# Attention heads by pairs of key groups, with a quarter of the second exponentials kept in PSUM

## The edit

The 68 groups are taken in 34 pairs ("duos"), each with two of four score banks. Per pair ScalarE does one exponential of 1,024 columns into `p_hi`, one of 768 columns into `prob`, and one of the last 256 columns in place, in PSUM. GpSimd subtracts the 768 columns and VectorE the 256, with PSUM as its first operand (in the last pair 256 and 768). `p_hi` and `p_lo` have three slots and `prob` two; value products run two pairs behind the scores. Maxima of later heads are spread over the pairs by `maxima_in` and use banks 6 and 7, and `pmax` holds two heads. The shift is one reduction with `negate=True`; the constant 2^11 factor is dropped, and the mask row has 1/64 instead of 0 at valid keys, so the maxima carry a constant offset that the shift takes over. A head's output is made in four steps, spread over pairs, each with one PSUM operand. Loops are unrolled, and `keep_clock`, which multiplies into a spare bank, is called in some more places.

```diff
-P_SLOTS = 4
...
+NG = HEADS * NPAIR
+DUOS = NG // 2
+PV_RING = 3
+PROB_RING = 2
+PV_LAG = 2
+WIDE = 2 * 2 * T
+POOL_LO = 3 * T
+POOL_LAST = T
+VALID = 1.0 / 64.0
 LATE = 4
-LAG = 3
...
-        bank = [stack.enter_context(nc.psum_tensor(f"bank{i}", [P, 512], F32))[:] for i in range(8)]
+        psum = stack.enter_context(nc.psum_tensor("banks", [P, 8 * 512], F32))
+        bank = [psum[:, i * 512:(i + 1) * 512] for i in range(8)]
...
-        pmax = v(take(H2 * NPAIR), "p (a n) -> p a n", a=H2)
+        pmax = v(take(H2 * 2 * NPAIR), "p (a n) -> p a n", a=H2)
...
-        prob = v(take_p(P_SLOTS * 512), "p (s n) -> p s n", s=P_SLOTS)
-        p_hi = v(take_p(P_SLOTS * 512, F16), "p (s n) -> p s n", s=P_SLOTS)
-        p_lo = v(take_p(P_SLOTS * 512, F16), "p (s n) -> p s n", s=P_SLOTS)
+        prob = v(take_p(PROB_RING * POOL_LO), "p (s n) -> p s n", s=PROB_RING)
+        p_hi = v(take_p(PV_RING * WIDE, F16), "p (s n) -> p s n", s=PV_RING)
+        p_lo = v(take_p(PV_RING * WIDE, F16), "p (s n) -> p s n", s=PV_RING)
...
+        def pool_part(k):
+            return POOL_LAST if k == DUOS - 1 else POOL_LO
+        def duo_of(h):
+            return h * NPAIR // 2
+        def maxima_in(k):
+            return {1: (21, 22), 2: (23, 24), 3: (25, 26, 27)}.get(k, range(2 * k + 20, min(2 * k + 22, NG)))
...
-            pool.memset(q_max[:, :, :, DH:DH + 1], 0.0)
+            pool.memset(q_max[:, :, :, DH:DH + 1], -BIG * VALID)
...
-            pool.memset(mask16, 0.0)
+            pool.memset(mask16, VALID)
...
+            def prob_low(k):
+                pool.wait_ge(sem("exp_done"), k + 1)
+                if k >= PV_RING:
+                    pool.wait_ge(sem("pv_done"), 2 * (k - PV_RING + 1))
+                n = pool_part(k)
+                pool.tensor_tensor(p_lo[:, k % PV_RING, 0:n], prob[:, k % PROB_RING, 0:n],
+                                   p_hi[:, k % PV_RING, 0:n], ALU.subtract).then_inc(sem("plo0_done"), 1)
+            for k in range(DUOS):
+                prob_low(k)
...
-            def exp_group(n, s):
-                act.wait_ge(sem("s_done"), n + 1)
...
+            def exp_duo(k):
+                both = psum[:, (k % 2) * WIDE:(k % 2 + 1) * WIDE]
+                n = pool_part(k)
+                act.wait_ge(sem("s_done"), k + 1)
+                if k >= PV_RING:
+                    act.wait_ge(sem("pv_done"), 2 * (k - PV_RING + 1))
+                act.activation(p_hi[:, k % PV_RING], both, ACT.Exp, scale=1.0 / (RANGE * RANGE)
+                               ).then_inc(sem("exp_high"), 1)
+                if k >= PROB_RING:
+                    act.wait_ge(sem("plo0_done"), k - PROB_RING + 1)
+                act.activation(prob[:, k % PROB_RING, 0:n], both[:, 0:n], ACT.Exp,
+                               scale=1.0 / (RANGE * RANGE)
+                               ).then_inc(sem("exp_done"), 1)
+                act.wait_ge(sem("exp_high"), k + 1)
+                act.activation(both[:, n:], both[:, n:], ACT.Exp, scale=1.0 / (RANGE * RANGE)
+                               ).then_inc(sem("exp_kept"), 1)
+            for k in range(DUOS):
+                exp_duo(k)
...
-                    link(dve.tensor_scalar(mask16[0:NCTX // P], mask8, BIG, -BIG, ALU.mult, ALU.add), "mask16_done")
+                    link(dve.tensor_scalar(mask16[0:NCTX // P], mask8, BIG + VALID, -BIG, ALU.mult, ALU.add), "mask16_done")
...
+            def next_max(n):
+                group_max(n, n % (2 * NPAIR), 6, n % 2)
             def head_shift(h):
 
                 dve.wait_ge(sem("max_done"), NPAIR * (h + 1))
-                link(dve.tensor_reduce(shift, pmax, AX.X, ALU.max))
-                link(dve.tensor_scalar(q_exp[:, :, h, DH], shift, -1.0, P_SCALE_LOG * RANGE * RANGE,
-                                       ALU.mult, ALU.add), "shift_done")
+                at = h % 2 * NPAIR
+                link(dve.tensor_reduce(q_exp[:, :, h, DH], pmax[:, :, at:at + NPAIR], AX.X, ALU.max, negate=True),
+                     "shift_done")
 
             def head_queries(h):
                 dve.wait_ge(sem("qe_mm"), h + 1)
-                link(dve.tensor_copy(qT_exp[0:KR, h], bank[6].bitcast(F16)[0:KR, 0:T]), "qe_done")
...
+                link(dve.tensor_copy(qT_exp[0:KR, h], bank[4 + h % 2].bitcast(F16)[0:KR, 0:T]), "qe_done")
+            def prob_low(k):
+                dve.wait_ge(sem("exp_kept"), k + 1)
+                if k >= PV_RING:
+                    dve.wait_ge(sem("pv_done"), 2 * (k - PV_RING + 1))
+                n = pool_part(k)
+                kept = slice(k % 2 * WIDE + n, (k % 2 + 1) * WIDE)
+                dve.tensor_tensor(p_lo[:, k % PV_RING, n:], psum[:, kept], p_hi[:, k % PV_RING, n:],
+                                  ALU.subtract).then_inc(sem("plo1_done"), 1)
+            def head_output(h, step):
                 acc = v(bank[4 + h % 2][:, 0:2 * VD], "p (a d) -> p a d", a=2)
-                both_parts = two(v32[:, 0, 0, 0:2 * DH])
-                dve.tensor_copy(both_parts, acc[:, :, VL:VL + DH])
-                link(dve.reciprocal(rden, acc[:, :, V1]))
-                link(dve.tensor_tensor(both_parts, acc[:, :, 0:DH], both_parts, ALU.add))
-                for a in range(2):
-                    link(dve.scalar_tensor_tensor(o_sb[:, a, h * DH:(h + 1) * DH], both_parts[:, a], rden[:, a:a + 1],
-                                                  bw[:, C + h * DH:C + (h + 1) * DH], ALU.mult, ALU.add), "o_done")
+                both_parts = two(oT[:, 0, 0:2 * DH])
+                a = step % 2
+                if step == 0:
+                    dve.wait_ge(sem("pv_done"), NPAIR * (h + 1))
+                    link(dve.reciprocal(rden, acc[:, :, V1]))
+                if step < 2:
+                    ins = dve.scalar_tensor_tensor(both_parts[:, a], acc[:, a, VL:VL + DH], rden[:, a:a + 1],
+                                                   bw[:, C + h * DH:C + (h + 1) * DH], ALU.mult, ALU.add)
+                    if a:
+                        link(ins)
+                else:
+                    link(dve.scalar_tensor_tensor(o_sb[:, a, h * DH:(h + 1) * DH], acc[:, a, 0:DH], rden[:, a:a + 1],
+                                                  both_parts[:, a], ALU.mult, ALU.add), "o_done")
 
             head_shift(0)
             head_queries(0)
-            for h in range(HEADS):
-                def head_group(i, k):
...
+            for n in range(NPAIR, NPAIR + 4):
+                next_max(n)
+            for k in range(1, DUOS):
+                prob_low(k - 1)
+                for h in range(1, HEADS):
+                    if k == duo_of(h) - 1:
+                        head_queries(h)
+                for n in maxima_in(k):
+                    next_max(n)
+                for h in range(1, HEADS):
+                    if k == duo_of(h) - 2:
+                        head_shift(h)
+                    step = k - (duo_of(h) + PV_LAG + 1)
+                    if 0 <= step < 4:
+                        head_output(h - 1, step)
+            prob_low(DUOS - 1)
+            for step in range(4):
+                head_output(HEADS - 1, step)
 
...
             for g in range(last - 3, last + 1):
+                keep_clock({last - 2: 11, last - 1: 18}.get(g, 0), bank[1])
                 turn_keys(g, g % 2)
                 first_scores(g - 3, (g - 3) % 2)
             for g in range(last - 2, last + 1):
+                keep_clock(3, bank[1])
                 first_scores(g, g % 2)
 
-            def scores(h, i, n, s):
...
+            def scores(k):
+                if k >= 2:
+                    pe.wait_ge(sem("exp_done"), k - 1)
+                    pe.wait_ge(sem("plo1_done"), k - 1)
+                for j in range(2):
+                    h, i = divmod(2 * k + j, NPAIR)
+                    if i == 0 or k == 0:
+                        pe.wait_ge(sem("qe_done"), h + 1)
+                    into = bank[2 * (k % 2) + j]
+                    for t in range(2):
+                        at = slice(i * PAIR + t * P, i * PAIR + (t + 1) * P)
+                        pe.matmul(into[:, t * T:(t + 1) * T], keyA[:, h, at], qT_exp[:, h], start=True, stop=False)
+                        ins = pe.matmul(into[:, t * T:(t + 1) * T], keyB[:, h, at], qT_hh[:, h],
+                                        start=False, stop=True)
                 ins.then_inc(sem("s_done"), 1)
 
-            def weighted_values(h, i, n, s, first=False, last=False):
...
+            def next_scores(n):
+                max_scores(n // NPAIR, n % NPAIR, n, 6, n % 2)
+            def weighted_values(k):
+                s = k % PV_RING
+                for j in range(2):
+                    h, i = divmod(2 * k + j, NPAIR)
+                    if i == 0 and h >= 2:
+                        pe.wait_ge(sem("o_done"), 2 * (h - 1))
+                    for t in range(2):
+                        values = val16[:, 2 * i + t, h]
+                        for a in range(2):
```

(106 more changed lines are left out.)

## The computation

```python
xn, ln = layernorm(ctx), layernorm(layernorm(x))
q = ln @ Wq.T
k, v = split(concat([xn @ Wkv.T, ln @ Wlkv.T]))            # 4096 context keys and 256 latent ones
qn = rmsnorm(q, qn_g) * DIM_HEAD ** (-0.5)                  # 4 heads of 64
kn = rmsnorm(k, kn_g)
attn = jnp.einsum('bhid,bhjd->bhij', qn, kn)
attn = jnp.where(full_mask[:, None, None, :], attn, -jnp.finfo(attn.dtype).max)
attn = jax.nn.softmax(attn, axis=-1)
out = jnp.einsum('bhij,bhjd->bhid', attn, v)                # the heads stage ends here
x = x + out @ Wo.T + bo
x = x + delta(layernorm(x)); x = x + mlp(layernorm(x))      # triangular solve of 256 tokens, then an MLP
out = x + weight * expert(layernorm(x))                     # top-1 of 8 experts, 256 -> 1024 -> 256
```

## Baseline

| quantity | before |
|---|---|
| time, median of 3 runs (lowest to highest) | 305.89 us (301.57 to 307.4) |
| the profiled execution: its time, its span | 303.21 us, 301.4 us |
| mean granted TensorE clock, full speed is 1 | 0.972 |
| busy, share of the span: PE, DVE, ACT, POOL | 86%, 64%, 53%, 46% |
| first scores of the stage (L1392) start, last start | 105.3 us, 180.5 us |
| last value products (L1404) start | 183.6 us |
| ACT L650, 136 exponentials of 512 columns, mean | 621 ns |
| POOL L481, 68 subtractions of 256 columns, mean | 763 ns |
| DVE L876, 68 row maxima from PSUM, mean | 683 ns |

### One profiled run, no edit

One profiled execution on the slowest core, in us unless ns is written; L12 is line 12 of the kernel. 1 busy time (PEld: TensorE's weight loads), 2 busy tenths in 40 slices (PEclk: granted clock), 3 DMA queues, 4 the chain that ended last, 5 costly groups with the idle time before them and its releaser, 6 DMA issues.

```text
span 301.4 us, 6406 instructions
## 1 busy us (share of the span) xinstructions
PE 259.0 (86%) x2093; PEld 194.6 (65%) x2093; DVE 193.2 (64%) x528; ACT 161.1 (53%) x345; POOL 138.7 (46%) x172
## 2 busy tenths in 40 slices
PE   1999799999993699889888896899786799999985
PEld 0578687877882389678787674678664554555652
DVE  2638676777779889999998653666544746522102
ACT  1153777888887689789787992121001314332311
POOL 2856677787788367566655782352011500000000
PEclk9999799999999789999999998899999979999999
DMA  7934224434514940180450804991000001366611
GB/s 202 337 99 111 58 68 124 138 93 119 139 36 123 393 183 3 23 275 3 135 163 2 276 22 129 381 411 77 0 0 2 0 0 12 130 198 227 233 42 35
DMA packets 30368, 37.70 MB, mean 125 GB/s; under 512 B 2244, under 2 KB 26436, under 8 KB 30212
## 3 DMA queue, kind: packets, MB, share of 16 engines
q1 hardware_dynamic: 28736, 34.87, 35.7%
q10 hardware_dynamic: 1608, 2.51, 2.7%
HBM read 35.38 MB, written 0.26 MB: 118 GB/s over the span
## 4 chain that ended last, share of the span: by engine, by line
PE 38%; DVE 26%; issue 7%; POOL 7%; ACT 5%; DVEq 1%; POOLq 0%; ACTq 0%
PE bank L1257 8%; PE bank L1634 6%; PE bank L1595 5%; DVE S L876 4%; PE bank L1392 3%; PE bank L1404 3%; DVE S L981 3%; PE bank L1393 3%; PE bank L1341 3%; POOL S L443 2%; POOL S L438 2%; PE bank L1406 2%; POOL R L449 1%; DVE small L865 1%; ACT S L650 1%
## 5 line engine op out<-in xcount | busy, mean ns | idle before, releaser
L1257 PE MATMUL bank<-S 96*128 96x256 f32 (+4 forms) x368 | 86.3, 388 | 5.0 <-DVE S L1030 1.8
L1257 PEld LDWEIGHTS bank<-S 96*128 96x128 f32 (+2 forms) x368 | 67.7, 190 | 18.7 <-ACT S L533 4.4
L650 ACT ACTIVATE S<-bank 128x512 f16<-128x512 f32 (+1 forms) x136 | 68.5, 621 | 10.7 <-PE bank L1393 10.5
L481 POOL TENSOR_TENSOR S<-S 128x256 f16<-128x256 f32 x68 | 51.8, 763 | 29.2 <-ACT S L650 18.3
L876 DVE TENSOR_REDUCE S<-bank 128x2 f32<-128x512 f32 (+1 forms) x68 | 46.2, 683 | 1.6 <-PE bank L1341 0.9
L981 DVE TENSOR_TENSOR S<-S 128x256 f16<-128x256 f32 x68 | 32.1, 475 | 8.4 <-PE bank L1406 4.4
L1392 PE MATMUL bank<-S,R 128*128 128x256 f16 x136 | 34.3, 279 | 1.6 <-ACT S L650 1.1
L1393 PE MATMUL bank<-S,R 128*128 128x256 f16 x136 | 34.1, 277 | 0.0
L1404 PE MATMUL bank<-R,S 128*128 128x129 f16 x272 | 32.5, 220 | 1.2 <-POOL S L481 0.9
L1406 PE MATMUL bank<-R,S 128*128 128x65 f16 x272 | 30.7, 192 | 0.0
L1341 PE MATMUL bank<-R,S 128*128 128x256 f16 (+1 forms) x136 | 27.3, 285 | 2.9 <-DVE S L876 2.5
(11 more groups left out here) (209 smaller groups left out, 412.2 us busy)
## 6 DMA issues: line engine op xcount, KB each, us to landing
R<-in_wo_dram SPq DMA_DIRECT2D x11, 1024.0 KB, 5.8
R<-in_wi_dram SPq DMA_DIRECT2D x6, 1024.0 KB, 12.6
wi_res<-in_wi_dram SPq DMA_DIRECT2D x5, 1024.0 KB, 7.5
S<-in_ctx_dram SPq DMA_DIRECT2D x16, 192.0 KB, 2.7
S<-in_ctxT_dram SPq DMA_DIRECT2D x16, 192.0 KB, 2.7
R<-R SPq DMA_DIRECT2D x13, 128.0 KB
rowv<-in_rows_dram ACTq DMA_DIRECT2D x1, 1280.5 KB, 9.8
S<-in_gates_dram SPq DMA_DIRECT2D x1, 768.0 KB, 4.6
```

What stands on the lines that cost most here:

```text
L481: pool.tensor_tensor(p_lo[:, s, 0:T], prob[:, s, 0:T], p_hi[:, s, 0:T], ALU.subtract).then_inc(sem("plo0_done"), 1)
L650: ins = act.activation(dst[:, s], bank[s % 2], ACT.Exp, scale=1.0 / (RANGE * RANGE))
L1257: ins = pe.matmul(dst, lhsT[k], rhs[k], start=k == 0, stop=k == n - 1)
```

## Timing with the edit

Change in run time: -3.1%.

| quantity | before | after |
|---|---|---|
| time, median (lowest to highest) | 305.86 us (301.57 to 307.4) | 294.75 us (294.4 to 295.76) |
| the profiled execution: its time, its span | 303.21 us, 301.4 us | 294.6 us, 292.8 us |
| busy, share of the span: PE, DVE, ACT, POOL | 86%, 64%, 53%, 46% | 89%, 60%, 54%, 48% |
| first scores start, last value product starts | 105.32, 183.68 us | 104.94, 176.15 us |
| second residual sum (first DVE work that needs the whole projection) starts | 189.99 us | 180.86 us |

The ratio of the times is 0.969, with a 95% interval of 0.965 to 0.973: 3.1% faster. The stage from the first scores to the last value product fell from 78.4 to 71.2 us, 7.2 us of the 8.6 us by which the spans differ; from the last value product to the second residual sum another 1.6 us went (6.3 to 4.7). The rest of the program is the same length within half a microsecond.

A forecast was written before the change was run, and what follows sets the result against it. TensorE was to become the limit, with little slack from score banks. The stage, 56 + 13 + 4.5 = 73.5 us, is 5 less; with clock products and a shorter last output, 8 less than 305.9: 298 us, range 291.5 to 304.5.

The forecast's parts named there:

- TensorE at 2.02 us a pair of key groups: Heads stage: a pair of groups costs TensorE the same 2.02 us as before, and TensorE becomes the limit.
- 2.15 us assumed for 26 pairs: Heads stage, pairs with maxima: score banks coming free late leave little slack, so 2.15 us each, 56 us together.
- The sum: Whole kernel: stage 73.5 us, 5 less, plus clock and last-output gains; 8 us less than 305.9.
- the 1 to 2 us for the clock at the start: Start of the heads, slow clock of 0.70: extra products that keep the clock return 1 to 2 us.
- The last head at 1.9 us a pair: Last head, without maxima, at ScalarE's pace: the other 7 steps at 1.9 us, 13 us together.
- likely 1.8: ScalarE, per pair: 2,048 columns in three instructions for four, at most 1.97 us, likely 1.8.
- VectorE at no more than 1.86 us a pair: VectorE, per pair: drops one subtraction, leaving 2 x 0.69 + 0.48, at most 1.86 us.
- Head boundaries absorbed by maxima that run ahead: Three head boundaries, where scores waited for the shift: maxima that run ahead absorb them; no separate size given.
- GpSimd at about 1.6 us a pair: GpSimd, per pair: its 768 columns take about 1.6 us, going by 1.13 us for 512.
- Products that keep the clock: Extra TensorE products: return 1 to 2 us at the start and about 1 us of 3 us behind the heads.
- the forecast's separate half microsecond for the shorter last output: End of the heads: the shorter last head output gives half a microsecond.
- The route to a slower kernel: VectorE's fixed order delays freeing score banks: 2.5 us a pair, stage 87 us, kernel about 312; slower by over 2% 0.08.

## Looking back

### Why the prediction was right

The measured time, 294.75 us, lies in the forecast range of 291.5 to 304.5 us, 3 us under the forecast of 298, and the direction was right. The limit that the forecast named, TensorE, was the right one. What opened the way to it was only half seen: the forecast counted fewer subtractions, and did not know that VectorE, reading an operand from PSUM, no longer waits for GpSimd, which proved to carry most of the gain. That its stage came out right owes something to luck.

The main cause of the gain is room on VectorE. Before, VectorE was full, busy 38.9 of 40 us (110 to 150 us), and TensorE waited for it at every head boundary and once more in the second and third heads: 2.6 us for three shifts and 1.9 us for two row maxima that came late, behind a head's output. In the new kernel VectorE's subtractions take 14.9 us instead of 32.1. Most of that is that there are half as many; waiting for GpSimd was about 3.4 us of the old sum. But the wide subtractions of GpSimd (768 columns, 1.64 us) would have made that wait much longer, and here the last quarter of the second exponential in PSUM decides: VectorE's subtraction from PSUM does not wait for GpSimd. With these exponentials put back in SBUF, and everything else as new, VectorE's subtractions took 31.0 us again, 16 us more, each that waited ending 0.28 us after GpSimd's. TensorE again waited for shifts and maxima, and the stage from first scores to last value product took 77.4 us instead of 71.2, against 78.4 before. So 6.2 of its 7.2 us were gone, and the kernel took 301.68 us.

The new order then fills the room: with the shift put back at the head boundary the stage took 75.0 us, 3.8 more. The order without the room gave nothing: added alone to the kernel before, it left the time where it was, at a ratio of 0.999 (0.994 to 1.003). The parts depend on each other, so their prices do not add up. Nor does it take much room: with VectorE's columns doubled again, 512 a pair, but from PSUM, it was busy 38.0 of 40 us and the stage still took only 73.4 us.

Point by point:

- TensorE at 2.02 us a pair of key groups, the limit after the change: right, 2.01 us measured.
- 2.15 us assumed for 26 pairs, since score banks come free late: the mis-sized term. Most steps took 2.00 or 2.01 us, five took 2.14 to 2.55 and two about 1.56, so the 26 steps lasted 52.9 us (104.94 to 157.81) rather than 56. TensorE waited for VectorE's subtraction ahead of its scores only 1.6 us in the whole stage, in five waits.
- The sum: the stage came out at 71.2 us (52.9, 13.6 and 4.7) for 73.5 (56, 13 and 4.5). But the 1 to 2 us for the clock at the start were counted beside the stage and lie within it, so of these 2.3 us little more than half a microsecond is left: by the spans the change gained 8.6 us for a forecast of 8. The rest of the 3 us is the starting point. The rows were read from an execution of 303.21 us, and the 8 us taken off the median, 305.9, whose further loss the new kernel does not have.
- The last head at 1.9 us a pair: right, 1.91 us. ScalarE takes 0.91, 0.70 and 0.30 us for its three exponentials, 1.91 in all, so the "likely 1.8" for ScalarE was slightly low.
- VectorE at no more than 1.86 us a pair: right as a bound (two maxima in 1.39 us and a subtraction of 0.42), but for a reason the forecast had not seen. It counted one subtraction dropped and did not ask what the operand in PSUM does. With the same number of subtractions, all from SBUF, each took 913 ns on average instead of 439.
- Head boundaries absorbed by maxima that run ahead: nearly right, given the room; all three together cost 0.9 us over a step, 5.4 before. The forecast treated it as an effect of order alone, and alone it gives nothing.
- GpSimd at about 1.6 us a pair: right, 1.64 us.
- Products that keep the clock, 1 to 2 us at the start and about 1 us behind the heads: the other way round in size. Without the added products the stage was 0.9 us longer and the stretch behind the heads 1.6 us longer, at a granted clock of 0.66 from 180 to 185 us instead of 1.00; the forecast's separate half microsecond for the shorter last output did not show, since without the clock products that stretch was as long as before, 6.3 us.
- The route to a slower kernel, 2.5 us a pair because VectorE frees score banks late: it did not occur. With VectorE's share doubled again, to 512 columns a pair, steps grew to no more than 2.13 us between a head's output and the next boundary, and the stage to 73.4 us.

Pairing pays for the third exponential: with groups taken singly ScalarE needed 1.05 us a group and was never idle, and the kernel took 299.11 us.

What stays open: the size of that last price, which the ratios put at 3.6 us and the profiled executions at 1.8. The operand in PSUM was not tried alone in the kernel before, where the wait for GpSimd was small. The new kernel also has four score banks instead of two; no run goes back to two, so how much of the gain needs them is not shown, only that with four of them and no operand in PSUM the gain was gone. The single-reduction shift and the new mask offset were not tried by themselves.

### What to carry to other kernels

When two or more engines are level, look at the one that also carries the work done once per outer step: its spare time, not its position in the program, decides whether that work hides. Here reordering paid only after room had been made. A VectorE instruction whose duration varies while its shape does not may be waiting for GpSimd; compare the end times of the two, and if they keep a fixed distance, give VectorE an operand in PSUM. An extra instruction on a nearly full ScalarE can be paid for by making all of them wider.

### What the runs showed of the hardware

- Two subtractions from SBUF, one on GpSimd and one on VectorE, did not overlap. With GpSimd's of 768 columns beside it, 22 of VectorE's ended 0.28 us after GpSimd's, whether they started 0.01 or 1.35 us after it. It goes the other way too: where VectorE's started first, GpSimd's took 1.87 to 1.93 us instead of 1.64. With one operand in PSUM the 256 columns took a median of 425 ns beside a busy GpSimd, no more than the 426 ns median from SBUF in the kernel before with the new order.
- ScalarE's exponentials followed each other after 0.91 us for 1,024 columns, 0.70 for 768, 0.49 for 512 (all to SBUF) and 0.30 for 256 (back to PSUM): about 0.8 ns a column and 0.1 us for each instruction. The Trainium skill, "ScalarE: Activation LUTs", section "What ACT_TABLE_LOAD costs", gives 0.833 ns an element, which these rows nearly meet.
- Without the added clock products the granted clock was 0.81, 0.84 and 0.66 in the three stretches of 5 us from 95 to 110 us, and with them 0.97, 0.69 and 1.00 in the new kernel: one slow stretch less. In the profiled execution with single groups, which has the same products, it was 1.00 in all three, so their effect differs between runs.
